# A metaformer layer: the reciprocal root of the convolution's norm on VectorE by Newton steps, in place of GpSimd's pow

## The diff under test

GpSimd's pow is gone. VectorE makes the reciprocal root of the 4 values per partition itself: an integer shift and a subtraction from a constant give a first value, and three Newton steps of three operations follow, each operation waiting for the one before. That is 11 operations of 128x4 for each block. They stand at slot 6 of the block's count, ahead of that slot's corner sums; the norm stays at slot 8. GpSimd's pow of the first norm (another function) stays.

```diff
--- before.py
+++ after.py
@@ -54,10 +54,12 @@
 COLS, LEAD, MOST = 32, 16, 32
 
 
-X_LOAD, SUM0, SUM1, POW, NORM, TURN, LOGIT, TOP = -9, -3, 4, 9, 8, 9, 13, 14
+X_LOAD, SUM0, SUM1, ROOT, NORM, TURN, LOGIT, TOP = -9, -3, 4, 6, 8, 9, 13, 14
 HOT, COUNT, TW, STARTS, PLACE, POS = 15, 16, 16, 17, 18, 19
 LOAD, X_TURN, X_COPY, L1, PICK, GELU, L2, Y_COPY = -3, 0, 1, 2, 2, 3, 4, 4
 TOPS = 2 + 2 * BT + 1
+NEWTON = 3
+ROOT_OPS = 2 + 3 * NEWTON
 
 
 def tokens(g):
@@ -213,7 +215,7 @@
 
         stats, mv = sb("stats", [P, BT, 6]), sb("mv", [P, BT, 2])
         veps, rstd, mhalf = sb("veps", [P, BT]), sb("rstd", [P, BT]), sb("mhalf", [P, BT])
-        std = sb("std", [P, BT])
+        std, slope, half_bits = sb("std", [P, BT]), sb("slope", [P, BT]), sb("half_bits", [P, BT], i32)
         std1, mean = sb("std1", [P, KEPT, BT]), sb("mean", [P, KEPT, BT])
         logit, top8, topi = sb("logit", [P, BT, NE]), sb("top8", [P, BT, 8]), sb("topi", [P, BT, 8], u32)
         topf, gap, tnh = sb("topf", [P, COLS // 2, 2]), sb("gap", [P, COLS // 2]), sb("tnh", [P, COLS // 2])
@@ -438,9 +440,6 @@
             pool.wait_ge(s_border, 16 * 4 * BATCH)
 
             for slot in range(END):
-                if (s := super_at(slot, POW)) is not None:
-                    pool.wait_ge(eps_done, s + 1)
-                    pool.tensor_tensor(out=rstd[:], in0=veps[:], in1=mhalf[:], op=ALU.pow).then_inc(rstd_done, 1)
                 if slot < SLOTS:
                     s, p = divmod(slot, PAIRS)
                     at(pool, stt, 6 * (slot - GP) + 6)
@@ -726,6 +725,24 @@
                     dve.wait_ge(agg, BT * (s + 1))
                     dve.tensor_scalar(veps[:], mv[:, :, 1], 1e-5, None, ALU.add).then_inc(eps_done, 1)
 
+            def root(s):
+
+                k = [ROOT_OPS * s]
+
+                def link(ins):
+                    k[0] += 1
+                    ins.then_inc(rstd_done, 1)
+                    dve.wait_ge(rstd_done, k[0])
+
+                dve.wait_ge(eps_done, s + 1)
+                link(dve.tensor_scalar(half_bits[:], veps[:].bitcast(i32), 1, None, ALU.logical_shift_right))
+                link(dve.tensor_scalar(rstd[:].bitcast(i32), half_bits[:], -1.0, float(0x5f3759df), ALU.mult, ALU.add))
+                for _ in range(NEWTON):
+                    link(dve.tensor_tensor(slope[:], rstd[:], rstd[:], ALU.mult))
+                    link(dve.scalar_tensor_tensor(out=slope[:], in0=slope[:], scalar=-0.5, in1=veps[:], op0=ALU.mult, op1=ALU.mult))
+                    link(dve.scalar_tensor_tensor(out=rstd[:], in0=slope[:], scalar=1.5, in1=rstd[:], op0=ALU.add, op1=ALU.mult))
+                assert k[0] == ROOT_OPS * (s + 1)
+
             def top_two(s):
 
                 gi = GROUP_OF_SUPER[s]
@@ -809,8 +826,9 @@
                             dve.wait_ge(comb, 2 * n + 1)
                         dve.scalar_tensor_tensor(out=acc[:, n % NACC, :], in0=yg[:, n % NYG, kk, :], scalar=tw[:, gi % NG, t, kk:kk + 1],
                                                  in1=acc[:, n % NACC, :], op0=ALU.mult, op1=ALU.add).then_inc(comb, 1)
+                if (s := super_at(slot, ROOT)) is not None:
+                    root(s)
                 if (s := super_at(slot, NORM)) is not None:
-                    dve.wait_ge(rstd_done, s + 1)
                     dve.tensor_copy(mean[:, s % KEPT, :], mv[:, :, 0]).then_inc(kept, 1)
                     dve.tensor_tensor(std[:], veps[:], rstd[:], ALU.mult).then_inc(s_std, 1)
                     for t in range(BT):
```

## The program it belongs to

```python
x = x + _L0_conv_ref(_ln_c(x), ...)        # 4 images of 64x64 pixels, 256 channels; 9 taps, 4 corners each
t = _to_tokens(x)                          # 16384 tokens
t = t + _L0_ffn_ref(_ln_t(t), ...)         # _ln_t: (t - mean) / sqrt(var + 1e-5), then 8 experts, top 2

def _ln_t(v, eps=1e-5):
    m = jnp.mean(v, axis=-1, keepdims=True)
    s = jnp.var(v, axis=-1, keepdims=True)
    return (v - m) / jnp.sqrt(s + eps)
```

## Baseline

| | |
|---|---|
| median of 3 runs | 2550.43 us (2546.56 to 2552.7) |
| the profiled execution | 2552.25 us, its span 2550.4 us |
| TensorE, weight loads | 2316.8 us busy (91%), 2067.1 us (81%) |
| VectorE | 1885.0 us (74%) |
| ScalarE | 1576.1 us (62%) |
| GpSimd | 1711.1 us (67%) |
| mean granted clock of TensorE | 0.977 of full speed |
| chain that ended last, by engine | PE 28%, DMA 23%, DVE 17%, POOL 14%, issue 9%, ACT 7% |

### Profiler output for the unedited kernel

The page is one execution under the profiler, slowest core; times in us unless marked ns, Lnnn a source line. Parts: engine busy times, 40 slices in busy tenths (PEclk is TensorE's granted clock), DMA queues, the critical chain, the costliest instruction groups (busy, mean ns, idle before and its releaser), DMA issues.

```text
span 2550.4 us, 48440 instructions
## 1 busy us (share of the span) xinstructions
PE 2316.8 (91%) x14358; PEld 2067.1 (81%) x14358; DVE 1885.0 (74%) x5488; ACT 1576.1 (62%) x3808; POOL 1711.1 (67%) x1735
## 2 busy tenths in 40 slices
PE   7798998968999999999999998999999997898895
PEld 6788987857898888888888987888888886787784
DVE  4788898867787789778877888778967896675012
ACT  4554654535666666667666776666666765576675
POOL 1665655777557777777777777777777777655345
PEclk9899999989999999999999999999999999999998
DMA  9999999989999999999999999999999998996465
GB/s 316 369 396 393 389 405 351 324 321 360 335 328 349 376 383 358 349 360 398 363 349 347 392 371 351 352 380 367 341 359 365 383 364 297 357 338 188 144 196 170
DMA packets 369422, 869.58 MB, mean 341 GB/s; under 512 B 49160, under 2 KB 178440, under 8 KB 368912
## 3 DMA queue, kind: packets, MB, share of 16 engines
q0 software_dynamic: 190464, 671.20, 70.8%
q1 hardware_dynamic: 177440, 193.70, 22.2%
q10 hardware_dynamic: 1264, 1.59, 0.2%
HBM read 724.43 MB, written 141.90 MB: 340 GB/s over the span
## 4 chain that ended last, share of the span: by engine, by line
PE 28%; DMA 23%; DVE 17%; POOL 14%; issue 9%; ACT 7%; ACTq 2%; SPq 1%; POOLq 0%; DVEq 0%
DMA arena<-corner_table,plan_st 14%; PE psum L929 11%; POOL arena L453 10%; DVE arena L848 5%; DMA xin<-usort 5%; PE psum L1014 5%; PE psum L973 5%; DVE psum L848 4%; PE psum L1001 3%; POOL usort L470 3%; ACT tile_buf L568 2%; DMA yg<-ysort,pos 2%; ACTq L584 1%; POOL yg L484 1%; PE psum L991 1%
## 5 line engine op out<-in xcount | busy, mean ns | idle before, releaser
L453 POOL DMA_INDIRECT arena<-corner_table,plan_st x1152 | 1134.2, 985 | 503.9 <-issue 244.8
L929 PE MATMUL psum<-wc_sb,bt 128*128 128x256 f32 x4608 | 1109.0, 384 | 28.4 <-ACT bt L557 28.3
L848 DVE SCALAR_TENSOR_TENSOR psum<-arena,plan_st,psum 128x256 f32<-128x256 f32 x1788 | 742.3, 483 | 305.0 <-ACT psum L552 302.9
L929 PEld LDWEIGHTS psum<-wc_sb,bt 128*128 128x128 f32 x4608 | 848.9, 192 | 128.9 <-ACT bt L557 30.5
L552 ACT ACTIVATE psum<-arena,plan_st 128x256 f32<-128x256 f32 x894 | 401.4, 475 | 244.5 <-DMA arena<-corner_table,plan_st 207.3
L557 ACT ACTIVATE bt<-psum 128x512 f32<-128x512 f32 x576 | 338.6, 588 | 185.2 <-PE psum L1001 183.3
L1001 PE MATMUL psum<-ident,arena 128*128 128x128 f32 x2304 | 354.4, 277 | 86.1 <-DVE arena L848 42.1
L1001 PEld LDWEIGHTS psum<-ident,arena 128*128 128x128 f32 x2304 | 284.0, 143 | 170.3 <-DVE arena L848 65.2
L848 DVE SCALAR_TENSOR_TENSOR arena<-arena,plan_st,psum 128x256 f32<-128x256 f32 x894 | 386.7, 473 | 0.0
L848 DVE SCALAR_TENSOR_TENSOR arena<-arena,plan_st 128x256 f32<-128x256 f32 x774 | 316.8, 477 | 88.3 <-ACT arena L552 87.8
L484 POOL DMA_INDIRECT yg<-ysort,pos x256 | 248.9, 972 | 148.8 <-issue 79.3
(11 more groups left out here) (107 smaller groups left out, 1877.2 us busy)
## 6 DMA issues: line engine op xcount, KB each, us to landing
xin<-usort SPq DMA_DIRECT2D x164, 256.0 KB, 6.7
ysort<-tile_buf SPq DMA_DIRECT2D x164, 256.0 KB
arena<-in_x SPq DMA_DIRECT2D x64, 512.0 KB, 12.4
corner_table<-arena SPq DMA_DIRECT2D x128, 256.0 KB, 7.8
arena<-corner_table,plan_st POOLq DMA_INDIRECT x1152, 7.1
out<-acc SPq DMA_DIRECT2D x128, 128.0 KB
usort<-xin SPq DMA_DIRECT2D x40, 256.0 KB
experts<-in_wblk SPq DMA_DIRECT2D x1, 4108.0 KB, 16.4
```

What stands on the lines that cost most here:

```text
L453: pool.indirect_dma_start(ring[r], None, tables[s // BLOCKS], bass.IndirectOffsetOnAxis(ap=plan_st[:, v // HU, CORNERS, v % HU:v % HU + 1] ...
L848: dve.scalar_tensor_tensor(out=dst, in0=ring[(2 * slot + t) % RING][:, q * C:(q + 1) * C], scalar=plan_st[:, v // HU, q, v % HU:v % HU + 1 ...
L929: ins = pe.matmul(psum[:, h, t * C:(t + 1) * C], bt[:, q % 2, n:n + P], wc_sb[:, w:w + C], start=False, stop=k9 == TAPS - 1 and k == KC - ...
```

## Expected

The prediction took GpSimd to set the pace between 1000 and 2200 us, with TensorE close behind. It summed 12 us gained less 7 us lost to about 5 us faster, 2545 us, range 2522 to 2570.

## Timing with the edit

New time over old: 0.9955, so close to no change.

| | before | after |
|---|---|---|
| median | 2550.06 us (21 runs) | 2537.61 us (21 runs) |
| ratio to before | | 0.9955, 95% interval 0.9947 to 0.9963 |
| VectorE busy | 1885.0 us | 1942.3 us |
| GpSimd busy | 1711.1 us | 1696.3 us |

The kernel is 0.45% faster, 11 to 12 us by that ratio. The execution that was profiled took 2550.01 us, the slowest of its 21, so this trace shows what stands where, and the gain is read from the medians.

A forecast was written before the change was run, and what follows sets the result against it.

The forecast's parts named there:

- GpSimd sets the pace between 1000 and 2200 us: In 1000 to 1400 us, 303 us busy plus about 0.30 us issue after each of 314 instructions makes some 398 of 400.
- The pow takes 1.24 us: GpSimd, pow's start to next gather's: 1.24 us a block, 40 us over 32 blocks, 21 us in 17 limiting blocks.
- TensorE, busy 377 of 400 us, takes over soon: Between 1000 and 2200 us TensorE soon limits, so of the 21 us freed on GpSimd only 12 us are gained.
- The chain is 2.3 us a block: VectorE's 11 operations: 74 us in all, mostly inside its waits; before 1000 us, 7 of some 26 us show as loss.
- The earlier root is worth nothing: At the norm: it waited hardly at all for the root, so having the root ready earlier gains nothing.
- The sum: Whole kernel: 12 us gained less 7 us lost, about 5 us faster, 2545 us.
- The slower end: Chain lands where the ring is short: some 24 us lost over 32 blocks, about 2568 us; slower by over 0.2%: 0.27.

## Afterwards

### Why the prediction was right, and which sizes were off

**The main cause.** GpSimd is the engine with hardly any slack from about 800 us to 2200 us, which is blocks 9 to 28 of the 32 blocks of 512 tokens, and a pow took about 0.95 us of it between two of the indirect gathers that it issues. Removing the pow with nothing in its place (the root a constant, as much work as before) made the kernel 0.6% faster (2533.4 us against 2548.5 us); VectorE's chain of 11 operations, 2.18 us a block and 70 us in all, gave back 0.16% (with the pow kept and the chain added, 1.0016, 1.0006 to 1.0027). The difference is the 0.45% that was measured for the change.

The stretch is shown by two runs. With an unused pow put back into blocks 9 to 28 of the changed kernel the gain was gone (1.0014); with it in the first 9 blocks the gain stayed (0.9952). It can also be followed in the traces, by the start of one operation for each block, the addition of epsilon to the variance: for blocks 9 and 28, first in the kernel before, then with no pow and no chain, then with three pows:

```profile
812.32 0.17 DVE L727 TENSOR_SCALAR veps<-mv 128x4 f32<-128x4 f32 x1
...
2107.37 0.17 DVE L727 TENSOR_SCALAR veps<-mv 128x4 f32<-128x4 f32 x1
```

```profile
809.36 0.17 DVE L724 TENSOR_SCALAR veps<-mv 128x4 f32<-128x4 f32 x1
...
2086.81 0.17 DVE L724 TENSOR_SCALAR veps<-mv 128x4 f32<-128x4 f32 x1
```

```profile
816.33 0.17 DVE L731 TENSOR_SCALAR veps<-mv 128x4 f32<-128x4 f32 x1
...
2143.11 0.17 DVE L731 TENSOR_SCALAR veps<-mv 128x4 f32<-128x4 f32 x1
```

These 19 blocks take 1295.05 us before, 1277.45 us without a pow and 1326.78 us with three. That is 17.6 us less for 19 pows of 0.95 us (18.1 us), and 31.7 us more for 38 pows of 1.0 us (38 us). Each of these is one execution, and the same span scatters: with the chain and no pow in it, it took 1289.2, 1283.1 and 1282.0 us in three traces, with the chain and the pow 1293.7 and 1295.3 us. So the traces show that the gain arises in this stretch, and its size is read from the medians. At block 9 the three traces lie within 7 us of each other, little more than two traces of kernels that do the same up to there (808.1 and 813.9 us, with the chain and no pow): even three pows in each of nine blocks do not stand out.

**Point by point.**

- *GpSimd sets the pace between 1000 and 2200 us, since its busy time and 0.30 us of issue for each instruction fill the stretch.* Right; the stretch begins a little earlier. The Trainium skill, "Perfetto Trace Analysis", section "Identifying the Most-Contended Engine", takes the occupancy percentage of GpSimd to find the bottleneck and for a fair measure of how close it is to its roofline; here the measurement decides otherwise, since 303 of 400 us busy (76%) was a full engine once the 0.30 us gaps of its 314 instructions are added.
- *The pow takes 1.24 us, 21 us over the limiting blocks.* Too much. The 1.24 us, from the pow's start to the next gather's, holds 0.30 us of issue that the gather would have had anyway. The starts of the gathers on either side are 2.21 us apart with a pow and 1.26 us without: 0.95 us. Over 20 blocks that is 19 us, and 15 us arrive. That 19 is so near the 21 is luck: the price was too high by 0.29 us, and the stretch was counted as 17 blocks where it has 20. The Trainium skill, "Perfetto Trace Analysis", section "GPSIMD Engine Instruction", advises timing GpSimd's instructions by the spacing of consecutive starts and not by the reported duration. The trace agrees that the reported 1.05 us is not the cost, but the spacing from the start of the pow to that of the next gather, 1.24 us, lay further off; what gave the cost was the neighbours' spacing with the pow less that without it.
- *TensorE, busy 377 of 400 us, takes over soon, so only 12 us of the 21 arrive.* This is the term that was mis-sized: it took 9 us off, and 4 us of the real 19 failed to arrive. With no pow and no chain TensorE's busy time in 1000 to 2200 us rises from 1122.6 to 1136.6 us: it was not yet the floor. The rows of the kernel before and of that kernel:

```profile
1000.00:2200.00 1200.00, 1122.58 (x6804) 997.73 (x6803) 948.70 (x2673) 775.87 (x1903) 904.28 (x934) 0.99 0.98 359
...
1000.00:2200.00 1200.00, 1136.63 (x6905) 1010.97 (x6904) 961.76 (x2707) 789.03 (x1936) 896.20 (x926) 0.99 0.99 365
```

The DMA engines look as full as TensorE, with a busy share of 0.98 and 0.99 in these rows, but did not stop the gain: they moved 365 GB/s where they had moved 359. What GpSimd met more often without the pow was the end of its ring of gather buffers, which VectorE frees. Its waits for that in 1000 to 2200 us, before and with no pow and no chain:

```profile
POOL arena L453 <- DVE arena L848: 28.7, 61, 3.4
...
POOL arena L450 <- DVE arena L847: 49.1, 90, 2.5
```

About 0.30 us of each wait is the issue that any gather has, so 10 us of real waiting became 22 us, while the 8 us that GpSimd had waited for the variance went with the pow. Whether the missing 4 us went there is not shown by a run.
- *The chain is 2.3 us a block and lies mostly in VectorE's waits, 7 us of it showing before 1000 us.* Right in kind. A block's chain is 2.18 us, and about 4 us of its 70 us reach the end, less than the 7 us. Where along the run these 4 us arise is not settled; they are smaller than the differences between the traces. VectorE's larger share of the chain that ended last (17% before, 30% after) is not its price: with no pow and no chain of operations it already stood at 23%.
- *The earlier root is worth nothing, since the norm hardly waited for it.* The trace of the kernel before bears this out: over the whole run the norm waited for the pow twice, 1.1 us in all, and no run tried it by itself.

```profile
DVE mean L814 <- POOL rstd L443: 1.1, 2, 0.8
```

- *The sum, 12 us gained less 7 lost, 5 us faster, 2545 us.* The direction and the range held; the gain was 11 to 12 us, because 15 us arrived and not 12, with the loss to TensorE put too high, and VectorE's chain lost 4 us and not 7.
- *The slower end, 2568 us, by the chain landing where the ring is short.* It did not come: with the chain added and nothing removed the loss was 4 us, not 24.

**A rival that the runs excluded.** GpSimd also waited ahead of the pow until VectorE had finished the block's statistics, and this held the next gathers up too. The changed kernel with that wait put back, but no pow, took 2537.0 us (0.9961, 0.9948 to 0.9973), so no cost of the wait shows. Nor did the pow slow VectorE's own work: its corner sums take 483 ns on average with the pow and without it, as this group of the page after shows (742.3 us and 483 ns for the same 1788 before).

```profile
L866 DVE SCALAR_TENSOR_TENSOR psum<-arena,plan_st,psum 128x256 f32<-128x256 f32 x1788 | 742.6, 483 | 252.3 <-ACT psum L551 249.3
```

The Trainium skill, "SBUF — State Buffer", section "Who interferes with whom", says that a VectorE instruction with at most one input in SBUF does not contend with GpSimd outside the two-port modes. These sums read one wide operand from SBUF and one from PSUM, and the trace agrees: in the kernel before, the 16 such sums that ran wholly within a pow took 482 ns on average, as did those apart from one.

### What to carry to other kernels

Add each engine's issue gaps to its busy time before calling it idle: GpSimd showed 67% busy over the span, yet 303 us busy plus 314 gaps of 0.30 us filled 398 of 400 us, and 0.95 us taken from it was worth about 0.76 us of time in each of 20 blocks (15 us in all). Work moved to an engine that waits for the full one's results can be nearly free, even at more than twice the length: here 70 us on VectorE cost 4 us. Price an instruction between two others by how far apart its neighbours start with it and without it.

### What the runs showed of the hardware

A pow over 128x4 values on GpSimd costs 0.95 us between two gathers and about 1.0 us back to back, while VectorE's small dependent operations over the same 128x4 follow each other every 0.20 us, so that eleven of them take 2.18 us, little over twice one pow. On GpSimd the pow starts right behind the indirect gather ahead of it (0.02 us after its end), where a following gather starts 0.30 us after; the gather behind a pow starts 0.19 us after it.
